# Two buffers for the normalised results, and key and query loads of a pair in two parts

### Which function is being tuned?

```python
x = L0_attn_x                       # 2 x 2048 x 256, 16 heads of 16
xn = _layernorm(x, axis=-1)
x = x + _L0_attn_ref(xn, ...) + _L0_ffn_ref(xn, ...)
xn = _layernorm(x, axis=-1)
x = x + _L1_attn_ref(xn, ...) + _L1_ffn_ref(xn, ...)

# attention of layer 1, first half (layer 0: q and k have 3 columns a head)
scores = jnp.einsum('bhqd,bhkd->bhqk', q, k) * scale
scores = jnp.where(causal, scores, -jnp.inf)
y_ar = jnp.einsum('bhqk,bhkd->bhqd', jax.nn.softmax(scores, axis=-1), v)
```

### What does the change do?

`y` gets two buffers that alternate from group to group, with a semaphore each. Each pair's loads of keys and queries are issued in two parts, the first 512 (`TOK`) columns and the other 1536, on semaphores of their own; TensorE waits for the second at the pair's second group. The loads of pair 1 are put into the planned list of SyncE. The estimates of landing times that the plan uses change with it, and it now knows the wait for a stored y. Four engines wait at the start of a layer until GpSimd has cleared the semaphores of the stage before.

```diff
@@ -547,6 +547,8 @@
 
 def attention_lanes(S, put, turns):
     m = q = 0
+    for part in range(2):
+        put("sp", "pair", ("pair", (1, part)), 2.5 if turns == 1 else 6.0, [], ("pair", 1, part), lands=12.0)
     for u in range(S.HG * S.B):
         if turns > 1:
             put("sp", "values", ("values", (u,)), 0.5, [("values", u - 1)] if u else [], ("staged", u), lands=8.0)
@@ -574,10 +576,13 @@
                 q += 1
             put("dve", "sums", ("sums_out", (u, g)), 0.69, [("value", q - 1)], ("sums", u, g))
             put("pe", "turn_out", ("turn_out", (u, g)), 0.45, [("sums", u, g)], ("turn_out", u, g), frees=("y", u, g))
-            put("dve", "sums", ("turn_out", (u, g)), 0.75, [("turn_out", u, g)], ("y", u, g))
-            put("sp", "store_y", ("store_y", (u, g)), 0.5, [("y", u, g)], None)
+            n = S.GB * u + g
+            put("dve", "sums", ("turn_out", (u, g)), 0.75, [("turn_out", u, g)] + ([("y stored", n - 2)] if n > 1 else []), ("y", u, g))
+            put("sp", "store_y", ("store_y", (u, g)), 0.5, [("y", u, g)], ("y stored", n), lands=12.0)
             if g == S.GB - 1 and u + 2 < S.HG * S.B:
-                put("sp", "pair", ("pair", (u + 2,)), 2.5 if turns == 1 else 6.0, [("scores", m - 1)], ("pair", u + 2), lands=8.0)
+                for part in range(2):
+                    put("sp", "pair", ("pair", (u + 2, part)), 2.5 if turns == 1 else 6.0, [("scores", m - 1)] if part == 0 else [],
+                        ("pair", u + 2, part), lands=6.0 + 6.0 * part)
             if g == S.GB - 1 and turns == 1 and u + 2 < S.HG * S.B:
                 put("sp", "values", ("values", (u + 2,)), 0.5, [("value", q - 1)], ("values", u + 2), lands=8.0)
 
@@ -591,9 +596,8 @@
                     w = TOK if c < g else (t + 1) * P
                     for j in range(4):
                         after = [("peak", k - MAX_BANKS)] if k >= MAX_BANKS else []
-                        opens = u > 1 and g == t == c == j == 0
-                        if opens:
-                            after.append(("pair", u))
+                        if u and g < 2 and t == c == j == 0:
+                            after.append(("pair", u, g))
                         put("pe", "peaks", ("peaks", (u, g, t, j, c, k)), w / 2400, after, ("peaks", k))
                         put("dve", "peak", ("peak", (u, g, t, j, c, k)), w / 960 + 0.155 + 0.05 * (c == g), [("peaks", k)], ("peak", k))
                         k += 1
@@ -955,7 +959,7 @@
         nm = sb("nm", [P, GT * 4])
         sumsT = sb("sumsT", [P, TOK])
         inv = sb("inv", [P, GT * 4])
-        y = sb("y", [P, GT, 4, HD])
+        y = [sb(f"y{n}", [P, GT, 4, HD]) for n in range(2)]
         acc = sb("acc", [P, GT, C])
         pick = sb("pick", [P, S.TILES, E])
         if stack:
@@ -1011,7 +1015,8 @@
         peak_full, peak_taken = sem("peak_full"), sem("peak_taken")
         shift_ready, causal_done, reach_set, ones_set = sem("shift_ready"), sem("causal_done"), sem("reach_set"), sem("ones_set")
         work_full, work_dve = sem("work_full"), sem("work_dve")
-        y_stored = sem("y_stored")
+        y_stored = [sem(f"y_stored{n}") for n in range(2)]
+        rest_in = [sem(f"rest_in{n}") for n in range(2)]
         chain, tick, setup = sem("chain"), sem("tick"), sem("setup")
         ff_stored = sem("ff_stored")
         work_act = sem("work_act")
@@ -1055,29 +1060,29 @@
 
         @block.sync
         def _(sp):
-            def load_pair(u):
+            sp.wait_ge(keep["cleared"], layer + 1)
+            apart(sp, tick)
+            def load_pair(u, part):
 
                 hg, b = divmod(u, S.B)
-                rows = slice(b * T, (b + 1) * T)
-                arrived = pair_in[u % 2]
+                cols = slice(TOK, T) if part else slice(0, TOK)
+                rows = slice(b * T + cols.start, b * T + cols.stop)
+                arrived = (rest_in if part else pair_in)[u % 2]
                 if stack:
-                    sp.dma_start(QT[u % 2][:, 0, :], d["qT0"][hg, :, rows]).then_inc(arrived, 16)
-                    if u == 0:
-                        sp.wait_ge(setup, 1)
-                        apart(sp, tick)
-                    elif u == 1:
-                        sp.wait_ge(ones_set, 2)
+                    sp.dma_start(QT[u % 2][:, 0, cols], d["qT0"][hg, :, rows]).then_inc(arrived, 16)
+                    if u < 2 and part == 0:
+                        sp.wait_ge(ones_set if u else setup, u + 1)
                         apart(sp, tick)
                     for j in range(4):
                         slot = slice(SLOT * j, SLOT * (j + 1))
-                        sp.dma_start(KZ[u % 2][slot, j, :], d["kT0"][hg, slot, rows]).then_inc(arrived, 16)
+                        sp.dma_start(KZ[u % 2][slot, j, cols], d["kT0"][hg, slot, rows]).then_inc(arrived, 16)
                 else:
                     heads = slice(hg % 2 * 4 * HD, (hg % 2 + 1) * 4 * HD)
                     for n, (q_part, k_part) in enumerate(PRODUCTS):
                         slot = slice(HD * n, HD * (n + 1))
-                        sp.dma_start(QT[u % 2][slot, :, :], d["qp"][q_part, hg // 2, heads, rows]
+                        sp.dma_start(QT[u % 2][slot, :, cols], d["qp"][q_part, hg // 2, heads, rows]
                                      .rearrange("(j e) t -> e j t", j=4)).then_inc(arrived, 16)
-                        sp.dma_start(KZ[u % 2][slot, :, :], d["kp"][k_part, hg // 2, heads, rows]
+                        sp.dma_start(KZ[u % 2][slot, :, cols], d["kp"][k_part, hg // 2, heads, rows]
                                      .rearrange("(j e) t -> e j t", j=4)).then_inc(arrived, 16)
 
             def load_values(u):
@@ -1102,18 +1107,19 @@
                 sp.dma_start(XT[c % 2][:], d[f"xnT{layer}"].rearrange("k p t -> p k t")[:, :, c * TOK:(c + 1) * TOK])\
                     .then_inc(group_in[c % 2], 16)
 
-            load_pair(0)
+            load_pair(0, 0)
             if stack:
-                for g in range(S.GB):
+                load_rows(0, 0)
+                load_pair(0, 1)
+                for g in range(1, S.GB):
                     load_rows(0, g)
                 load_values(0)
+                load_values(1)
+                load_shared1(sp, a, keep)
             else:
                 load_group(0)
+                load_pair(0, 1)
                 load_group(1)
-            load_pair(1)
-            if stack:
-                load_values(1)
-                load_shared1(sp, a, keep)
             for kind, args in plan.sp:
                 if kind == "store_y":
                     u, g = args
@@ -1121,12 +1127,13 @@
                     wait_freed(sp, ("y", u, g))
                     apart(sp, tick)
                     sp.dma_start(d[f"y{layer}"][hg, :, b * S.TB + g * GT:b * S.TB + (g + 1) * GT, :],
-                                 y[:].rearrange("p t h e -> p t (h e)")).then_inc(y_stored, 16)
+                                 y[(S.GB * u + g) % 2][:].rearrange("p t h e -> p t (h e)")).then_inc(y_stored[(S.GB * u + g) % 2], 16)
                 elif kind == "pair":
-                    u, = args
-                    sp.wait_ge(score_full, 4 * NQ * (u - 1))
-                    apart(sp, tick)
-                    load_pair(u)
+                    u, part = args
+                    if u > 1 and part == 0:
+                        sp.wait_ge(score_full, 4 * NQ * (u - 1))
+                        apart(sp, tick)
+                    load_pair(u, part)
                 elif kind == "values":
                     u, = args
                     if stack:
@@ -1248,7 +1255,8 @@
                     wait_full(sp, ("upped", KC * (c - 1) - 1))
                     apart(sp, tick)
                     load_group(c)
-            sp.wait_ge(y_stored, 16 * S.GB * UNITS)
+            for n in range(2):
+                sp.wait_ge(y_stored[n], 16 * S.GB * UNITS // 2)
             if stack:
                 for n in range(2):
                     sp.wait_ge(fo_stored[n], 16 * (S.TILES // 2))
@@ -1261,6 +1269,7 @@
         @block.gpsimd
         def _(pool_e):
             clear_stale(pool_e, keep["stale"])
+            pool_e.sem_inc(keep["cleared"], 1)
             if stack:
                 nc.gpsimd.memset(half[:], -0.5).then_inc(ones_set, 1)
                 pool_e.wait_ge(ones_set, 1)
@@ -1332,6 +1341,8 @@
 
         @block.scalar
         def _(act):
+            act.wait_ge(keep["cleared"], layer + 1)
+            apart(act, tick)
             act.wait_ge(logits, 1)
             nc.scalar.activation(big[3], big[2], ACT.Exp).then_inc(gate_exp, 1)
             for kind, args in plan.act:
@@ -1390,6 +1401,8 @@
 
         @block.vector
         def _(dve):
+            dve.wait_ge(keep["cleared"], layer + 1)
+            apart(dve, tick)
             links = Chain(dve, chain)
             if stack:
                 nc.vector.memset(KZ[0][:], 0.0).then_inc(setup, 1)
@@ -1459,9 +1472,10 @@
                     wait_full(dve, name)
```

(14 more changed lines are left out.)

### Where does the old version spend its time?

One profiled execution on the slowest core, in us unless ns is written; L12 is line 12 of the kernel. 1 busy time (PEld: TensorE's weight loads), 2 busy tenths in 40 slices (PEclk: granted clock), 3 DMA queues, 4 the chain that ended last, 5 costly groups with the idle time before them and its releaser, 6 DMA issues. The chain is left out here.

```text
span 3093.0 us, 50391 instructions
## 1 busy us (share of the span) xinstructions
PE 2626.9 (85%) x16658; PEld 1271.6 (41%) x16658; DVE 2297.9 (74%) x5728; ACT 1572.0 (51%) x3344; POOL 678.5 (22%) x862
## 2 busy tenths in 40 slices
PE   3639999999999999875845997989798969798699
PEld 2413554444444444213522333434343434342288
DVE  4869888888786969854875886878687858483366
ACT  1415666666666666662321544646464646466411
POOL 3246010111111110652122600001000000105654
PEclk8769999999999999997976998999899989899899
DMA  7564454444324241226878414132435262523664
GB/s 251 200 214 144 154 158 151 130 126 123 120 94 134 81 134 56 89 75 190 284 185 177 143 24 66 26 57 34 98 102 113 75 118 74 111 64 117 180 189 135
DMA packets 398539, 386.28 MB, mean 125 GB/s; under 512 B 106577, under 2 KB 351986, under 8 KB 397266
## 3 DMA queue, kind: packets, MB, share of 16 engines
q1 hardware_dynamic: 385122, 347.61, 40.6%
q0 software_dynamic: 13168, 35.55, 3.7%
HBM read 245.93 MB, written 137.12 MB: 124 GB/s over the span
## 5 line engine op out<-in xcount | busy, mean ns | idle before, releaser
L1344 ACT ACTIVATE layer_probs<-layer_score 128x512 f32<-128x512 f32 (+3 forms) x2560 | 1258.2, 534 | 972.7 <-PE layer_score L1565 905.9
L1421 DVE TENSOR_REDUCE layer_peaks<-layer_max 128x1 f32<-128x512 f32 x1536 | 968.7, 682 | 83.0 <-PE layer_max L1598 78.4
L1598 PE MATMUL layer_max<-layer_KZ,layer_QT 96*128 96x512 bf16 (+7 forms) x2560 | 808.2, 356 | 169.6 <-DMA layer_KZ<-kp 75.8
L1565 PE MATMUL layer_score<-layer_QT,layer_KZ 128*128 128x512 bf16 (+7 forms) x2560 | 815.0, 353 | 63.1 <-ACT layer_probs L1344 48.6
L1582 PE MATMUL layer_sums<-layer_probs,layer_V 128*32 128x512 f32 (+3 forms) x5120 | 586.4, 548 | 26.1 <-POOL layer_probs L1304 25.0
L1424 DVE CUSTOM_DVE_ANT_0 layer_max<-layer_max,layer_reach 128x128 f32<-128x128 f32 (+3 forms) x1024 | 481.7, 513 | 127.0 <-PE layer_max L1598 122.3
L1598 PEld LDWEIGHTS layer_max<-layer_KZ,layer_QT 128*128 128x128 bf16 (+1 forms) x2560 | 231.0, 98 | 650.7 <-DVE layer_peaks L1421 230.0
L1304 POOL TENSOR_SCALAR_AFFINE_SELECT layer_probs<-layer_probs 128x512 f32<-128x512 f32 x256 | 164.3, 643 | 1266.1 <-ACT layer_probs L1344 1265.7
L1565 PEld LDWEIGHTS layer_score<-layer_QT,layer_KZ 128*128 128x128 bf16 (+1 forms) x2560 | 241.3, 98 | 461.4 <-ACT layer_probs L1344 293.6
L1582 PEld LDWEIGHTS layer_sums<-layer_probs,layer_V 128*32 128x32 f32 x5120 | 115.4, 109 | 256.2 <-issue 198.8
L1667 PE MATMUL layer_work<-layer_w,layer_hT 128*128 128x256 f32 x536 | 157.1, 382 | 0.2 <-DVE layer_y L1464 0.2
(11 more groups left out here) (282 smaller groups left out, 2767.2 us busy)
## 6 DMA issues: line engine op xcount, KB each, us to landing
layer_w<-in_L_ffn_w SPq DMA_DIRECT2D x134, 512.0 KB, 4.2
layer_QT<-qp SPq DMA_DIRECT2D x48, 256.0 KB, 16.2
layer_KZ<-kp SPq DMA_DIRECT2D x48, 256.0 KB, 18.0
xs<-zeros SPq DMA_DIRECT2D x36, 256.0 KB, 3.0
layer_eg<-in_L_ffn_experts_gate SPq DMA_DIRECT2D x72, 128.0 KB, 2.1
layer_eu<-in_L_ffn_experts_up SPq DMA_DIRECT2D x72, 128.0 KB, 2.2
layer_ed<-in_L_ffn_experts_down SPq DMA_DIRECT2D x72, 128.0 KB, 2.2
layer_slot_x<-xs SPq DMA_DIRECT2D x18, 512.0 KB, 4.7
```

Source lines behind the costliest of these rows:

```text
L1344: nc.scalar.activation(probs[:, m // 4 % QUADS, j, q0:TOK], score_b[m % SCORE_BANKS][:, q0:TOK], ACT.Exp)\
L1421: nc.vector.tensor_reduce(peaks[:, 4 * t + j, ch:ch + 1], max_b[k % MAX_BANKS][:], AX_X, ALU.max)\
L1565: nc.tensor.matmul(dst[:, q0:TOK], keys, queries, start=True, stop=True).then_inc(score_full, 1)
L1598: nc.tensor.matmul(dst[:, 0:w], queries, keys, start=True, stop=True).then_inc(peak_full, 1)
```

### What were the times without the change?

| what | value |
|---|---|
| median of 3 runs | 3092.25 us (3089.63 to 3101.02) |
| the profiled execution's own time | 3094.73 us |
| its span in the trace | 3093.0 us |
| PE busy | 2626.9 us (85%) |
| DVE busy | 2297.9 us (74%) |
| ACT busy | 1572.0 us (51%) |
| POOL busy | 678.5 us (22%) |
| query loads of layer 1, `layer_QT<-qp` | 48 of 256 KB, median 16.2 us from issue to landing |
| key loads of layer 1, `layer_KZ<-kp` | 48 of 256 KB, median 18.0 us from issue to landing |

### Faster or slower?

The kernel now needs 3.2% less time.

The changed kernel took 2997.23 us, the median of 4 runs (2996.24 to 2999.51), against 3096.35 us for the kernel before in the same comparison: a ratio of 0.9683, with a 95% interval of 0.966 to 0.9705, or 99 us less. The profiled execution had a span of 2997.8 us where the one before had 3093.0.

The account below looks back on a forecast made before the run. The prediction took TensorE to set the pace in the second attention layer, so its idle time counts. Gains of 45 + 24 + 12 + 8 = 89 us, with 9 taken off, led to 3012 us, range 2980 to 3060.

Parts of the forecast that it names:

- The y buffer: Second attention layer: a second y buffer removes VectorE's six stands (85.8 us), saving 45 of PE's 57.1 us behind the maxima.
- That store behind the loads: Second attention layer: VectorE's 85.8 us of stands came from the previous y's store queued, it assumed, behind a pair's loads.
- Waiting for a quarter of a pair: Middle of second attention layer: PE first waits for 512 of 2048 columns, saving 24 of 34.1 us waiting for keys.
- The opening of layer 1: Layer 1's start: PE starts perhaps 15 us earlier, but values still come late, so 12 us gained.
- The opening of layer 0: Layer 0's start: a wait of 16.0 us shrinks by about 8 us.
- The 9 us taken off for twice as many issues and the new order: Losses from doubled load issues on SyncE's queue, waits for cleared semaphores and all engines' new order: 9 us.
- The strongest way to the other side: Doubled issues hold SyncE's queue, some 12 us for each of eight pairs, ending near 3110 us; slower by over 0.5%: 0.05.

### Why was the prediction right in the whole, and where its terms were off?

The kernel became 99 us faster, 3096 us to 2997; 3012 was forecast, 80 less than the 3092 known then, and 2997 lay inside the range. The main cause was the one forecast: with one buffer, VectorE could not write y until the store of the y before was over, and that store stood in SyncE's queue behind the 3 MB of a pair's keys and queries. Six times in layer 1 VectorE stood so, 85.8 us in all, and TensorE stopped behind it for want of a free bank. With two buffers alone put into the old kernel the time fell from 3099.2 to 3031.9 us; with a single buffer put back into the new one it rose from 2997.2 to 3078.4.

- **The y buffer, forecast at 45 us, measured 67 alone and 81 beside the split loads.** This was the term that was mis-sized most. It counted only what TensorE lost at the maxima (57.1 us) and took 12 off as many short waits, although four long ones (16.5, 16.0, 14.3 and 6.6 us) were 53.4 of them. It left out a 9.6 us wait in another matmul, of the expert part, for the same y. With it the five stops are 63.0 us, and with two buffers alone the five steps in time were 65.9. A stop also costs a little more than its own length, at a lowered clock. At pair 2 the old kernel lost 9.9 us through the stop against the one with two buffers, and 2.8 more in the 8 us behind it; at pair 3 it lost 16.4 and 2.3. Right after these stops the granted clock was 0.56 (over 7.5 us) and 0.50 (over 4 us, then 0.79 over 4), the lower of its two levels, 1.2 GHz, for a part of the time; with two buffers it was 1.00 at the same steps. By the Trainium skill, "TensorE: Matmul & The Clock Gate", Part 1, the array's clock is throttled by default and activity releases it; the trace agrees, with 1.00 before the stop at pair 1, 0.58 in it and 0.57 in the 8 us after it. At pair 1 the gain was only 11.6 us of a stop of 16.5, as TensorE then met another wait there.
- **That store behind the loads.** The prediction inferred it from the waits, and the issues showed it, in three forms. At pairs 2 and 6 the store was issued in 0.34 and 0.36 us and landed 23.1 and 23.6 us later, against 2.0 in the median. The Trainium skill, "DMA: Bandwidth & Descriptors", section "Queues, rings and completion order", says that each DMA engine consumes the descriptors of a ring in ring order; the trace agrees, with these numbers. At pairs 1, 3 and 4 SyncE was held in the issue of the store for 24.8, 25.0 and 21.8 us. At pair 5 it was held 22.7 us in the issue of an expert weight, and issued the store only after it.
- **Waiting for a quarter of a pair, forecast at 24 us in the middle of the layer.** With TensorE made to wait for whole pairs again the new kernel took 3024.1 us, 27 more. In the traces 12.5 of these arise at pair 5, 7.5 at pair 6, and 5.4 before layer 1 begins. So the size was near. What the sum missed is that this term and the first are not independent. At pair 6 before, TensorE's wait for keys (17.8 us) and VectorE's stand before y (18.1 us) ended 0.4 us apart: taking away one alone left the other. The signals of the split loads brought 8 us with one y buffer, within the noise, and 27 with two.
- **The opening of layer 1, forecast at 12 us, came to 8, and not for the reason given.** The number was near by luck. TensorE did start 22 us earlier (1606.39 instead of 1628.25 us), but that was worth nothing: with whole pairs waited for in the new kernel it started 32.0 us after the layer's first load instead of 8.5, and the first y came after 102.6 us instead of 103.8. The 8 us came with the new order and the split issues, which the prediction had on the side of the losses: with both the second buffer and the wait by parts undone, the first y came after 104.0 us, against 111.8 in the old kernel. What sets it is GpSimd's first causal mask, 94.1 us after the first load before and 85.6 after. The prediction also said that the values come behind both pairs' loads and hold the opening. They did come late, but with the values loaded first the time stayed at 2996.7 us, as the mask comes behind scatters of rows in GpSimd's list. With four masks moved ahead of scatters the first y came 16.0 us earlier, the next masks met the next scatters, and at the end 3.5 us were left, not clear of noise.
- **The opening of layer 0, forecast at 8 us, gave nothing.** TensorE's wait of 16.0 us shrank to 14.7, and its first matmul of the scores came at 182.2 us before and 182.3 after. The key loads there wait for the zeroing of their buffer, 3.47 us on VectorE, and are issued only at 177.8 us before and 179.0 after: 11.6 of the 16.0 us lay before the loads, not in them. From their issue to the matmul it was 4.4 us before and 3.2 after. Nor would an earlier start have helped. TensorE next waited for VectorE, 9.4 us before and 10.9 after, and in the new kernel with whole pairs waited for it started 4.7 us later and had the first y no later (239.7 us against 240.1).
- **The 9 us taken off for twice as many issues and the new order were not lost.** With the second buffer and the wait by parts undone, the new kernel was 11 us faster than the old one. Its trace shows a gain of 8 us at the opening of layer 1 and a loss of 4.8 in layer 0. The strongest way to the other side was SyncE's queue held up for 12 us a pair. The 12 more issues of a pair did take 5.6 us more (11.1 us instead of 5.5 for pair 2), but SyncE was held in the issues behind them anyway until about the time the loads had landed, and this hold was shorter after the change, 11.7 to 18.8 us at pairs 1 to 5 instead of 12.5 to 25.0. The loads of pair 2 had landed 29.2 us after the first of their issues, against 30.4 before.

### What carries over to other kernels?

When an engine that paces another waits for a small store, look at what was issued ahead of that store on the same queue. Here 3 MB of loads turned 2 us into 23 to 28 at five pairs of a layer and delayed the store's issue at a sixth, and a second buffer of one tile was worth more than all splitting and reordering of the loads. Price such a stand by the idle time of the engine that sets the pace, wherever it appears, and add what the clock gives up after a stop, 2 to 3 us here. A start that is 22 us earlier is worth nothing when another engine's list sets the first result. Where two waits end at the same moment, test them together: at pair 6 each fix alone brought nothing, and both together 7 us.

### What did the runs show of the hardware?

- Between 1872 and 1884 us of the kernel before, the 16 DMA engines were busy at a share of 0.99 and moved 163 GB/s, less than the 284 GB/s of the busiest slice of that profile. What ran there were mostly a pair's loads, to 16 partitions each; that their shape is the reason for the lower rate was not tested.
- The issue of a transfer, 0.3 to 0.5 us in most cases, held SyncE far longer when it came just after a pair's loads, in the kernel before as in the changed one: for 12.5 to 25.0 us at pairs 1 to 5 before, for 11.7 to 18.8 after. Everything behind it in SyncE's list was late by that much. It was a store of y at three pairs, a load of the layer's input at one and an expert weight at another.
- A scatter of a row tile takes GpSimd 0.97 us and one follows the other every 1.27 us, so masks that come behind a list of them wait for the whole list: four masks moved ahead of scatters brought the first y 16.0 us forward and the second 3.5.
